# Attention's output product in three fp32r products instead of fp32

### What does this kernel compute?

```python
x = x + attn(layernorm(x)); x = x + recurrence(layernorm(x), ctx, ctx); x = x + experts(layernorm(x))

def attn(x, ...):
    q, k, v = proj(wq, bq), proj(wk, bk), proj(wv, bv)
    # filtered spectra of q and k, modulus of their product, back to time
    attn_time = irfft(abs(q_filt * conj(k_filt)))
    attn = softmax(attn_time, axis=2)
    out = irfft(rfft(attn, axis=2) * rfft(v, axis=2))
    out = einsum('bse,fe->bsf', out, wo) + bo
    h = x + out
    return layernorm(h) * ln_gamma + ln_beta
```

### What does the change do?

The weights `wo` are loaded into scratch and split once at the start into a high part (ScalarE) and a low part (GpSimd), as the other weights are. ScalarE writes the normalised sums as fp32r, `ot_hi`; VectorE takes the same sums from PSUM, scales them and subtracts `ot_hi`, giving `ot_lo`, after its magnitudes and ahead of the next normalisation. TensorE waits for `ot_lo` and runs twelve fp32r products where it ran four fp32 ones. To make room, the block of zeros that SyncE stores to the dispatch buffer is half as large and is stored twice as many times.

```diff
@@ -159,13 +159,13 @@
 
         raw = {"wqk": scratch(KB * 2 * E).rearrange("p (k n) -> p k n", k=KB),
                "wv": scratch(KB * E).rearrange("p (k n) -> p k n", k=KB),
-               "minus0": scratch(NF), "evens": scratch(2 * NF)}
+               "minus0": scratch(NF), "evens": scratch(2 * NF),
+               "wo": scratch(KB * E).rearrange("p (k n) -> p k n", k=KB)}
         raw["rows"] = scratch(2 * NF)
         raw["cols"] = scratch(2)
-        shape = {"wqk": [P, KB, 2 * E], "wv": [P, KB, E], "minus0": [P, NF], "evens": [P, 2 * NF], "rows": [P, 2 * NF], "cols": [P, COPIES]}
+        shape = {"wqk": [P, KB, 2 * E], "wv": [P, KB, E], "wo": [P, KB, E], "minus0": [P, NF], "evens": [P, 2 * NF], "rows": [P, 2 * NF], "cols": [P, COPIES]}
         hi = {name: sb(name + "_hi", shape[name], F32R) for name in raw}
-        lo = {name: sb(name + "_lo", shape[name], F32R) for name in ("wqk", "wv", "minus0", "evens")}
-        wo = sb("wo", [P, KB, E])
+        lo = {name: sb(name + "_lo", shape[name], F32R) for name in ("wqk", "wv", "minus0", "evens", "wo")}
         fwd = sb("fwd", [P, SB, 2 * NF])
         inv = sb("inv", [P, 2, S])
         mask = sb("mask", [P, 2])
@@ -208,7 +208,8 @@
         gs = sb("gs", [P, 2, E])
         rz = sb("rz", [P, KB])
         zrow = sb("zrow", [1, E])
-        ot = sb("ot", [P, KB, S])
+        ot_hi = sb("ot_hi", [P, KB, S], F32R)
+        ot_lo = sb("ot_lo", [P, KB, S], F32R)
         hh = sb("hh", [P, SB, E])
         tt = sb("tt", [P, SB, E])
         st2 = sb("st2", [P, SB, 6])
@@ -233,7 +234,7 @@
         sq_done, mag_done, p2_done, p_ready, a_done = sem("sq_done"), sem("mag_done"), sem("p2_done"), sem("p_ready"), sem("a_done")
         e_ready, A_done, g_ready, rz_ready = sem("e_ready"), sem("A_done"), sem("g_ready"), sem("rz_ready")
         zrow_ready, z_turned = sem("zrow_ready"), sem("z_turned")
-        ot_done, ot_ready, y_done, h_ready = sem("ot_done"), sem("ot_ready"), sem("y_done"), sem("h_ready")
+        ot_done, ot_ready, ot_lo_ready, y_done, h_ready = sem("ot_done"), sem("ot_ready"), sem("ot_lo_ready"), sem("y_done"), sem("h_ready")
         ln2_stats, ln2_aggr, ln2_ve, ln2_rstd = sem("ln2_stats"), sem("ln2_aggr"), sem("ln2_ve"), sem("ln2_rstd")
         bx_ready, t_ready, x2_ready = sem("bx_ready"), sem("t_ready"), sem("x2_ready")
 
@@ -246,7 +247,7 @@
         later = sem("later_loaded")
         ctx_loaded, sq_ready, sums_ready, x2_stored = sem("ctx_loaded"), sem("ctx_sq_ready"), sem("sums_ready"), sem("x2_stored")
         zeros_ready, zero_stored = sem("zeros_ready"), sem("zero_stored")
-        zeros = sb("zeros", [P, 8 * ROW])
+        zeros = sb("zeros", [P, 4 * ROW])
         zero_rows = zeros[:, :].rearrange("p (j c) -> p j c", c=ROW)
 
         NLOAD = 11
@@ -276,7 +277,7 @@
                 for row in (0, LOW_ROW):
                     sp.dma_start(raw["rows"][row:row + 1, :], a["rows"]).then_inc(loaded, 16)
                 sp.dma_start(mask[:, :], a["cols"]).then_inc(loaded, 16)
-                sp.dma_start(wo[:, :, :], kxm(a["wo_t"])).then_inc(loaded, 16)
+                sp.dma_start(raw["wo"], kxm(a["wo_t"])).then_inc(loaded, 16)
                 sp.dma_start(inv[:, :, :], kxm(a["inverse"])).then_inc(loaded, 16)
                 with sp.Fori(1, B) as i:
                     sp.wait_ge(x_loaded, i * 16)
@@ -293,12 +294,12 @@
                 sp.dma_start(ident[:, :], a["ident"]).then_inc(later, 16)
 
                 sp.wait_ge(zeros_ready, 2)
-                with sp.Fori(0, NSLOT // (P * 8)) as r:
-                    sp.dma_start(dispatched.rearrange("(r p j) e -> p r (j e)", p=P, j=8)[:, r, :], zeros[:, :]).then_inc(zero_stored, 16)
+                with sp.Fori(0, NSLOT // (P * 4)) as r:
+                    sp.dma_start(dispatched.rearrange("(r p j) e -> p r (j e)", p=P, j=4)[:, r, :], zeros[:, :]).then_inc(zero_stored, 16)
                 with sp.Fori(0, B) as j:
                     sp.wait_ge(x2_ready, j * 2 + 2)
                     sp.dma_start(x2.rearrange("(k n) t b e -> (n t) b k e", k=SB)[:, j], resid[:, j]).then_inc(x2_stored, 16)
-                sp.wait_ge(zero_stored, 16 * (NSLOT // (P * 8)))
+                sp.wait_ge(zero_stored, 16 * (NSLOT // (P * 4)))
                 sp.wait_ge(later, 16 * (len(later_w) + 1))
                 sp.wait_ge(x2_stored, 16 * B)
 
@@ -384,7 +385,7 @@
                 for row in (0, LOW_ROW):
                     nc.scalar.activation(hi["rows"][row:row + 1, :], raw["rows"][row:row + 1, :], ACT.Copy).then_inc(w_hi, 1)
                 nc.scalar.activation(hi["cols"][:, :], raw["cols"][:, 0:1].broadcast_to([P, COPIES]), ACT.Copy).then_inc(w_hi, 1)
-                for name in ("wv", "minus0", "evens"):
+                for name in ("wv", "minus0", "evens", "wo"):
                     nc.scalar.activation(hi[name][tuple([slice(None)] * len(shape[name]))], raw[name], ACT.Copy).then_inc(w_hi, 1)
                 act.wait_ge(scaled, KB)
                 nc.scalar.activation(hi["wqk"][:, :, :], raw["wqk"], ACT.Copy).then_inc(w_hi, 1)
@@ -412,7 +413,7 @@
                         for n in range(KB):
                             act.wait_ge(ot_done, j * KB + (n + 1))
                             act.sem_inc(waited_act, 1)
-                            nc.scalar.activation(ot[:, n, :], bank[OUTPUT[n]][:, 0:S], ACT.Copy, scale=rz[:, n:n + 1]).then_inc(ot_ready, 1)
+                            nc.scalar.activation(ot_hi[:, n, :], bank[OUTPUT[n]][:, 0:S], ACT.Copy, scale=rz[:, n:n + 1]).then_inc(ot_ready, 1)
                     if front:
                         act.wait_ge(p2_done, i * 2 + 2)
                         if back:
@@ -558,6 +559,10 @@
                         nc.vector.tensor_tensor(p2[0:1, E:2 * E], sqs[0:1, 0:E], sqs[0:1, E:2 * E], ALU.mult).then_inc(p2_done, 1)
                         dve.wait_ge(mag_done, i + 1)
                         nc.vector.tensor_tensor(p2[:, 0:E], mag[:, 0:E], mag[:, E:2 * E], ALU.mult).then_inc(p2_done, 1)
+                    if back:
+                        for n in range(KB):
+                            dve.wait_ge(ot_ready, j * KB + (n + 1))
+                            nc.vector.scalar_tensor_tensor(ot_lo[:, n, :], bank[OUTPUT[n]][:, 0:S], rz[:, n:n + 1], ot_hi[:, n, :], ALU.mult, ALU.subtract).then_inc(ot_lo_ready, 1)
                     if ahead:
                         layernorm1(i + 1, False)
                     if end:
@@ -670,11 +675,12 @@
                     if back:
                         if not front:
                             keep_warm(2)
-                        pe.wait_ge(ot_ready, j * 2 + 2)
+                        pe.wait_ge(ot_lo_ready, j * 2 + 2)
                         pe.wait_ge(h_ready, j + LN_RING - 1)
                         for s in range(SB):
-                            for k in range(KB):
-                                nc.tensor.matmul(bank[7][:, s * E:(s + 1) * E], ot[:, k, s * P:(s + 1) * P], wo[:, k, :], start=(k == 0), stop=False)
+                            for n, (lhs, rhs) in enumerate(three_products((ot_hi, ot_lo), (hi["wo"], lo["wo"]))):
+                                for k in range(KB):
+                                    nc.tensor.matmul(bank[7][:, s * E:(s + 1) * E], lhs[:, k, s * P:(s + 1) * P], rhs[:, k, :], start=(n == 0 and k == 0), stop=False)
                             last = nc.tensor.matmul(bank[7][:, s * E:(s + 1) * E], ones3[:, :], bias_parts[:, 3 * E:4 * E], start=False, stop=True)
                         last.then_inc(y_done, 1)
                 program(body, pe)
```

### What did one profiled run look like?

How to read it: one execution, slowest core, us unless ns; L and a number is a source line. 1 busy time by engine, 2 the same in 40 slices (tenths; PEclk the granted TensorE clock), 3 DMA queues, 4 the chain that set the end, 5 groups by cost and what they waited for, 6 DMA issues and landing times. The chain is left out here.

```text
span 974.5 us, 25077 instructions
## 1 busy us (share of the span) xinstructions
PE 883.9 (91%) x9114; PEld 787.6 (81%) x9129; DVE 628.4 (64%) x1868; ACT 415.0 (43%) x993; POOL 374.4 (38%) x388
## 2 busy tenths in 40 slices
PE   1769999999889999999999986799999799999991
PEld 1557777777677888888888875799999799999991
DVE  5537887887745767777777654975666365556650
ACT  1345666656343344344443422233333255555541
POOL 4114334443430010010010000577740178888876
PEclk9998999999998999999999965899999899999996
DMA  4389300000020001001000002034323467677544
GB/s 149 97 269 411 136 14 19 22 22 22 33 66 2 24 24 46 24 22 43 22 22 24 13 13 68 28 120 146 126 88 60 105 132 135 126 136 137 98 66 48
DMA packets 77964, 76.84 MB, mean 79 GB/s; under 512 B 20538, under 2 KB 74062, under 8 KB 76622
## 3 DMA queue, kind: packets, MB, share of 16 engines
q1 hardware_dynamic: 62692, 58.14, 20.1%
q0 software_dynamic: 14592, 17.33, 9.7%
q10 hardware_dynamic: 618, 0.54, 0.2%
HBM read 34.94 MB, written 38.93 MB: 76 GB/s over the span
## 5 line engine op out<-in xcount | busy, mean ns | idle before, releaser
L1578 POOL DMA_INDIRECT out<-tok,slot_beside x80 | 126.5, 1581 | 85.5 <-ACT tok L1679 65.3
L1089 PEld LDWEIGHTS bank<-blend_hi,a_part 128*128 128x128 f16 x3072 | 103.6, 97 | 43.1 <-DVE blend_hi L878 32.8
L1089 PE MATMUL bank<-blend_hi,a_part 128*128 128x16 f16 x3072 | 117.1, 170 | 7.4 <-DVE blend_hi L878 7.2
L980 ACT ACTIVATE state<-bank 128x32 f32<-128x32 f32 x256 | 50.5, 197 | 170.9 <-PE bank L1089 168.4
L878 DVE TENSOR_TENSOR blend_hi<-gate,state 128x32 f16<-128x32 f32 x256 | 49.3, 193 | 77.3 <-ACT state L980 75.6
L795 POOL TENSOR_SCALAR ve_in<-mv_in 128x2 f32<-128x2 f32 x16 | 3.5, 217 | 225.4 <-DVE mv_in L837 225.4
L1427 POOL DMA_INDIRECT dispatched<-tok,slot_rank x64 | 66.3, 1036 | 29.7 <-issue 19.2
L1089 PE MATMUL bank<-blend_lo,a_part 128*128 128x16 f16 x1024 | 64.0, 171 | 0.0
L337 POOL TENSOR_TENSOR ctx_sq<-tok 128x512 f32 (+1 forms) x16 | 16.6, 1039 | 103.8 <-DVE sums_all L526 78.9
L881 DVE TENSOR_TENSOR blend_lo<-blend,blend_hi 128x32 f16<-128x32 f32 x256 | 49.1, 192 | 8.9
L602 PE MATMUL bank<-fwd,xn 128*128 128x256 f32 x128 | 34.1, 414 | 21.0 <-DVE xn L455 21.0
(11 more groups left out here) (301 smaller groups left out, 2822.7 us busy)
## 6 DMA issues: line engine op xcount, KB each, us to landing
dispatched<-zeros SPq DMA_DIRECT2D x10, 1088.0 KB, 15.4
tok<-dispatched SPq DMA_DIRECT2D x40, 256.0 KB, 2.9
resid<-in_x SPq DMA_DIRECT2D x16, 256.0 KB, 2.7
tok<-in_ctx_t SPq DMA_DIRECT2D x2, 2048.0 KB, 12.0
x_after_attention<-resid SPq DMA_DIRECT2D x16, 256.0 KB, 2.1
resid<-x_after_attention SPq DMA_DIRECT2D x16, 256.0 KB, 2.7
tok<-xf SPq DMA_DIRECT2D x16, 256.0 KB, 2.5
out<-resid SPq DMA_DIRECT2D x64, 64.0 KB
```

The costliest lines, as they stand in the source:

```text
L980: nc.scalar.activation(state[q][:, :, t, :], acc[q][:, :, t, :], ACT.Tanh, scale=1.0 / (A_UP * UP)).then_inc(tanh_done, 1)
L1089: last = nc.tensor.matmul(acc[q][:, m, t, :], a_part[i][:, k, m * P:(m + 1) * P], operand[:, k, :], start=False, stop=False, skip_group_ch ...
L1578: nc.gpsimd.indirect_dma_start(out=rows_out, out_offset=bass.IndirectOffsetOnAxis(beside[:, j, k, 1:2].bitcast(U32), 0), in_=yo[j % ECH][: ...
```

### What were the times without the change?

| | |
|---|---|
| median of 3 runs | 972.02 us (971.41 to 972.28) |
| the profiled execution | 976.35 us, span 974.5 us |
| PE busy | 883.9 us, 91% of the span |
| DVE busy | 628.4 us, 64% |
| ACT busy | 415.0 us, 43% |
| granted TensorE clock, mean | 0.956 |

### What happened to the run time?

The edit cost 0.63% of the run time.

| | before | after |
|---|---|---|
| median | 973.04 us (11 runs, 971.41 to 976.9) | 980.26 us (11 runs, 977.97 to 981.87) |
| profiled execution, span | 976.35 us, 974.5 us | 981.53 us, 979.7 us |
| ratio after/before | | 1.0063 (95%: 1.0047 to 1.0079) |

The kernel became slower by 0.63%, about 6.1 us. Set on the 972.02 us of the start, the ratio gives 978.1 us; the forecast was 977.4 us with 974.0 to 980.2. The plain medians of the eleven runs differ by 7.2 us, and the plain median after, 980.26 us, lies just above the range.

What follows compares the result with a forecast made beforehand. A ring through TensorE's output product was taken to set the 13.17 us turn. About 0.33 us more per turn over thirteen turns, 4.3 us, and about 1 us in the last gave +5.4 us: 977.4 us, range 974.0 to 980.2.

Steps and rivals of the forecast that it cites:

- The wait: Ahead of the output product in each turn: TensorE waits for both low parts and starts some 0.7 us later.
- The shorter product: Output product and bias up to the next transform: twelve fp32r products take about 1.64 us instead of 2.05, 0.41 us less.
- first weight load in the open: At TensorE's later start of the output product: a weight load not hidden, named without a size of its own.
- net of 0.33: Per turn of the attention loop: the next transform (L602) starts about 0.33 us later.
- the ring of engines: Attention loop: output product, next transform, ScalarE's exponentials, VectorE's low parts, TensorE again set the 13.17 us turn.
- The other way out: Attention loop: slack takes in the 0.7 us, only 0.41 us less per turn is felt, about 967 us; faster 0.09.
- the wait for `fxt_lo`: Middle of the ring: it could hide the later start, but the exponentials pass it on; no size given.
- Thirteen turns: Attention turns left after the early ones whose delay vanishes: 13 x 0.33 = 4.3 us.
- The last turn: End of the attention loop: VectorE does both subtractions before residual steps and scan; the last sum comes about 1 us later.
- The start hides behind the transfer of the context: Start and first turns: added conversion and subtraction vanish in VectorE's 11.4 us stand near the third turn.

### Why was the prediction right?

The time was forecast at 977.4 us, +5.4, and came out at +6.1 us (4.6 to 7.7). The main cause is the wait that the change puts ahead of the output product: TensorE starts it 0.91 us after the end of VectorE's squares' product (`p`) instead of 0.21 us, and the shorter product gives only 0.27 us of that back, so each turn of the attention loop takes 13.60 us instead of 13.17. With the wait alone, on fp32 products, the turn took 13.88 us and the kernel 0.93% longer (0.66 to 1.21); with the same work on VectorE but the wait moved behind the product, the turn was 13.13 us and the kernel as fast as before (0.9983 to 1.0029).

- **The wait, forecast at 0.7 us: right.** It was added up as what VectorE still has to do when the squares' product ends, two operations of 0.47 and 0.39 us. The trace after has both in 0.86 us from 166.51, of which 0.79 lie behind the end of `p`, and TensorE starts 0.12 us later: 0.70 us later than before, relative to that product. The Trainium skill (TensorE: Matmul & The Clock Gate, Architectural detail: the array is 16× 32×32, not 1× 128×128) says that VectorE's queue is strictly first in, first out; the trace agrees, since the first sums were ready at 165.89 and VectorE still did `p` first, at 166.17.
- **The shorter product, forecast at 0.41 us less: too large, 0.27 measured.** The stretch was forecast at 1.64 us from 0.12 us between fp32r products and 0.11 for each of two bias products; twelve and two of these are 1.66. In the trace all fourteen follow at 0.12, 1.68 us, and the start costs 0.10 more: the first two products took 0.34 us to the next (167.49 to 167.83) where the following pairs took 0.24. This is not the price of the wait for VectorE: where no low part was formed the first two took 0.34 us as well (166.25 to 166.59). Together 1.78. The prediction named that first weight load in the open, but its terms, 0.7 less 0.41, leave at most 0.04 us for it in the net of 0.33. A turn costs 0.43 us more.
- **That the ring of engines has no slack to swallow the wait: right.** The other way out, that only the shorter product is felt and the time falls to 967 us, failed twice. The ring (output product, next transform, ScalarE's exponentials, their low parts, TensorE again) passed the wait on in full: 13.17 + 0.71 = 13.88 us with the wait alone. And even without any wait, with no low part formed, the shorter product is worth 0.04 us per turn and not 0.4. A second chain then holds the turn at 13.13 us: ScalarE's roots, VectorE's low parts of them, the residual, the scan of the context and `fxt_lo`, the low part of the next sequence's transform, for which TensorE stands 0.38 us. The prediction named the wait for `fxt_lo`, but not how near this chain is.
- **Thirteen turns count: nearly.** Twelve full turns lie between the wait for the context and the last, 12 x 0.44 = 5.3 us. The number of turns was one too high and the cost of a turn 0.1 us too low; 4.3 us were forecast for the turns.
- **The last turn, forecast at about 1 us: right in kind, 1.35 us measured.** The last sum (the output product added to the normalised input) came 1.03 us later, counted from VectorE's last product with the spectrum of v, as VectorE first has to end the low parts and the work behind them. The pair of scalings behind it (`tt`) took 1.21 instead of 0.88 us. GpSimd's addition to the residual (265.10 to 266.36) now lies across its start at 265.83. No experiment was made for this 0.33 us, but the six traces line up: the pair took 0.88 us where it shared 0.15 us with the addition (two kernels), 1.13 where it shared 0.46 (no low part formed at all), and 1.21 to 1.22 where it shared 0.53 to 0.55 (three kernels). So it goes with the overlap and not with the low parts. The Trainium skill (SBUF — State Buffer, SBUF: two separate sides) describes a port pair that VectorE, in an operation with two inputs in SBUF, and GpSimd hold one instruction at a time. The trace agrees in kind: the pair grew by 0.2 us less than it shared. No run here shows the port itself.
- **The start hides behind the transfer of the context: right.** The start's part of the change alone measured 0.9996 (0.9977 to 1.0015).

The number is in part luck. The terms as measured add up to 6.6 us where 5.3 to 5.4 were forecast. The spans of the two profiled executions differ by 5.2 us, with the context landing 2.9 us earlier and the later stages 1.5 us longer, neither of which was forecast.

What stays open: the fp32r products without wait and low part measured 2.4 us below before (0.6 to 4.3), of which the turns of the attention account for 0.4.

### What carries over to other kernels?

Price a split into high and low parts by when the low part is ready, not only by the product it makes cheaper: on a ring with TensorE busy all but a few tenths of a us, 0.27 us saved in the product did not pay for 0.70 us of standing in front of it. Before counting the gain, look whether the wait can stand ahead of the first product that reads the late operand, or the late operand's work ahead of other work of that engine; neither was run here, but with the wait moved behind the product the 0.43 us per turn were gone. And before shortening a link look for the next ring: here a second one stood only 0.04 us below the first, so that the link was worth almost nothing even free of charge.

### What was not expected of the hardware?

The same shortening of the product was worth 0.28 us per turn with the wait ahead of it (13.88 to 13.60) and 0.04 us without it (13.17 to 13.13): the value of a faster instruction depended on which of two rings was the longer. And the landing of the same context transfer moved between 67.4 and 70.6 us over six profiles whose starts barely differ, half the size of the effect looked for, so single runs of two such kernels can't be compared by their totals; the turn, equal within 0.03 us over twelve turns of a run, can.

Two things moved that no term was made for. A pair of VectorE operations grew from 0.88 to 1.21 us when a GpSimd addition came to lie across it. And early in the recurrence TensorE's granted clock stood at its lower level, 1.2 GHz: for some 10 us in the profiles of the change and of the wait alone, and for some 7 us in the other four (estimates from stretches of 4 us at 0.50 to 0.88 of full speed). In the 12 us before it fell TensorE had been busy for 2.5 to 3.8 us of every 4. The first 36 steps of the recurrence took 42.9 and 42.7 us in those two, and 41.1 to 41.8 in the others.
